# Graph attention: a second two-part fp16 tile per head, a fourth rectified row, and another order in the first head

## The diff under test

Tiles 2 and 6 of each head instead of tile 1 alone go in two fp16 halves, and four tiles instead of three get their leaky sum from ScalarE and a DMA. The low half of tile t - 3 is made in step t, between the two passes of a hard tile. The scaling of `Wh` for the fp16 products moves by one step, and the taking of finished columns (`take_enc`) to other steps. Before the first head, ScalarE serves the last x2 tile first and makes the first rectified row ahead of `wh_out`; VectorE's addition to the last x2 tile is put off; and the loads of the folded weights, `wv`, `v_row` and `w4` are issued later, with the row loads of heads 2 and 3 between them.

```diff
--- before.py
+++ after.py
@@ -31,8 +31,8 @@
 X_SCALE = 2.0 ** 11
 Y_SCALE = 2.0 ** 6
 TA = 6
-SPLIT = (1,)
-SOFT = (4, 7, 9)
+SPLIT = (2, 6)
+SOFT = (4, 6, 8, 10)
 AHEAD = 4
 WH_GAIN = 2.0 ** -9
 ED = 40
@@ -303,13 +303,14 @@
             return sum(u < t for u in SPLIT)
 
         hard = [s for s in range(2 * T) if s % T not in SOFT]
-        assert len(hard) % 4 == 0
+        soft_steps = [s for s in range(2 * T) if s % T in SOFT]
+        assert len(hard) % 2 == 0
 
         def score_buf(s):
 
             hh, t = divmod(s, T)
             if t in SOFT:
-                e = (hh + SOFT.index(t)) % 2
+                e = soft_steps.index(s) % 2
                 return E[:, e, :], nmax[:, 2 + e:3 + e]
             g = hard.index(s) % 2
             return G[:, g, :], nmax[:, g:g + 1]
@@ -433,10 +434,6 @@
                     sp.wait_ge(mask_ready, t - 1)
                 sp.dma_start(r_st[:, b, 0:N], adj[bass.ts(t, P), 0:N]).then_inc(ld_m[b], 16)
             tiles(sp, load_mask)
-            sp.wait_ge(x2T_ps, T)
-            sp.wait_ge(x2_kept, T)
-            sp.dma_start(w4, w4T.rearrange("(k p) d -> p k d", p=P)).then_inc(ld_mlp, 16)
-
             sp.wait_ge(ed_ready, T)
             sp.dma_start(scratch[:, 0, :], edrow[0:H, :]).then_inc(ed_stored, 16)
             sp.dma_start(scratch[:, 1, :], edrow[ED - H:ED, :]).then_inc(ed_stored, 16)
@@ -450,12 +447,19 @@
 
             sp.wait_ge(fold_stored[0], 16 * 3)
             sp.wait_ge(fold_stored[1], 16 * 2)
-            sp.wait_ge(wh_ps, T)
+            sp.wait_ge(d_used, 1)
+            load_d(2, 0)
+            sp.wait_ge(g_ready, T + TA)
             sp.dma_start(M32, folded[0:D, :].rearrange("(k p) d -> p k d", p=P)).then_inc(ld_fold, 16)
             sp.dma_start(w_row, folded[D:D + 1, :][0].partition_broadcast(P)).then_inc(ld_fold, 16)
+            sp.wait_ge(d_used, 2)
+            load_d(3, 1)
+            sp.wait_ge(g_ready, 2 * T + TA)
             sp.dma_start(wv, wvT.rearrange("(k p) d -> p k d", p=P)).then_inc(ld_qkv, 16)
             sp.dma_start(v_row, bv[0].partition_broadcast(P)).then_inc(ld_bv, 16)
-            with sp.Fori(1, H // 2) as hp:
+            sp.wait_ge(x2_kept, T)
+            sp.dma_start(w4, w4T.rearrange("(k p) d -> p k d", p=P)).then_inc(ld_mlp, 16)
+            with sp.Fori(2, H // 2) as hp:
                 sp.wait_ge(d_used, 2 * hp - 1)
                 load_d(2 * hp, 0)
                 sp.wait_ge(d_used, 2 * hp)
@@ -506,7 +510,7 @@
 
             for h in range(H):
                 for k in range(len(SOFT)):
-                    b = (h + k) % 2
+                    b = (h * len(SOFT) + k) % 2
                     pool.wait_ge(relu_part, len(SOFT) * h + k + 1)
                     nc.gpsimd.dma_start(E[:, b, :], drow[:, h % 2, 1, :], accum_op=ALU.add).then_inc(soft_landed[b], 16)
 
@@ -658,11 +662,10 @@
 
             tiles(act, project_out, 2)
             act.wait_ge(ay_done, T)
+            x2T_out(T - 1, 0)
             row_out(0)
-            x2T_out(T - 1, 0)
             row_out(1)
             row_out(2)
-            wh_out(T - 2, 1)
 
 
             def turned(s):
@@ -686,16 +689,20 @@
 
                 first = isinstance(hp, int) and hp == 0
                 hh, t = divmod(s, T)
-                k = SOFT.index(t)
-                u = hh * T + SOFT[0] if k == 2 else (hh - 1) * T + SOFT[k + 1]
+                i = soft_steps.index(s)
+                u = soft_steps[i - 2] if i >= 2 else soft_steps[i - 2] - 2 * T
                 if u >= 0 or not first:
                     act.wait_ge(p_ready, hp * 2 * T + u + 1)
                 if first and hh == 0:
                     act.wait_ge(row_ready, 2 * len(ROW))
                 else:
                     act.wait_ge(ld_d[hh], 16 * (hp + hh))
-                nc.scalar.activation(E[:, (hh + k) % 2, :], drow[:, hh, 0, :], ACT.Relu, scale=1.0 - LEAK,
+                nc.scalar.activation(E[:, i % 2, :], drow[:, hh, 0, :], ACT.Relu, scale=1.0 - LEAK,
                                      bias=es_pair[:, s:s + 1]).then_inc(relu_part, 1)
+
+            act.wait_ge(dve_g, 1)
+            leaky(0, SOFT[0])
+            wh_out(T - 2, 1)
 
             def exps(hp, ends=False):
                 first = isinstance(hp, int) and hp == 0
@@ -707,20 +714,20 @@
                     if not (first and s < 2):
                         act.wait_ge(pt_ps, n - 1)
                     if first and s == 1:
-                        act.wait_ge(pad_ready, 8)
+                        act.wait_ge(pad_ready, 7)
                     nc.scalar.activation(PR[s % 2][:, 0:N], src, ACT.Exp, scale=-1.0, bias=top).then_inc(p_ready, 1)
                     if first and s == 0:
                         wh_out(T - 1, 0)
                         act.wait_ge(wh_ready, T)
                     if not (first and s == 0):
                         take_pt(n - 1, (s - 1) % (2 * T))
-                    if t == 0:
+                    if t == 1:
                         h = 2 * hp + hh
                         if not (first and hh == 0):
                             act.wait_ge(o_done, (h - 1) * T + SPLIT[-1] + 1)
                         nc.scalar.activation(wh_parts[:, :, 1, 0:HD], Wh[:, :, bass.ts(h, 1), 0:HD].rearrange(
                             "p t h d -> p t (h d)"), ACT.Copy, scale=wh_sc[:, 0:1]).then_inc(wp_hi, 1)
-                    if t + AHEAD in SOFT:
+                    if t + AHEAD in SOFT and not (first and s == 0):
                         leaky(hp, s + AHEAD)
             exps(0)
             with act.Fori(1, H // 2) as hp:
@@ -1094,7 +1101,8 @@
                 layer_norm(ch, t, b, x2[:, b, :]).then_inc(x2_ready, 1)
                 assert ch.n == K1 - 1, ch.n
                 dve.wait_ge(x2_ready, t + 1)
-                v.tensor_tensor(r_x[:, t, :], x2[:, b, :], brow[:], ALU.add).then_inc(x2_kept, 1)
+                if before_end(t, 1):
+                    keep_x2(t, b)
                 v.memset(junk[:], 0.0).then_inc(dve_ln1, 1)
                 if at_least(t, 1):
                     x2T_low(t - 1, 1 - b)
@@ -1102,6 +1110,9 @@
                     logits(t - 2, b)
                 if at_least(t, 3):
                     take_ed(t - 3, 1 - b)
+
+            def keep_x2(t, b):
+                v.tensor_tensor(r_x[:, t, :], x2[:, b, :], brow[:], ALU.add).then_inc(x2_kept, 1)
 
             def x2T_low(t, b):
                 dve.wait_ge(x2T_hi, t + 1)
@@ -1147,7 +1158,7 @@
             dve.wait_ge(e_ready, 2 * T)
             dve.wait_ge(mask_ready, T)
             dve.wait_ge(pad_ready, 6)
-            KG = 1 + len(hard) + 2 * (3 + 1)
+            KG = 1 + len(hard) + 2 * (2 + 2 * len(SPLIT))
 
             def take_enc(ch, h, bank, t0, nt):
 
@@ -1191,12 +1202,16 @@
                     if first and s == 1:
                         dve.wait_ge(ed_stored, 16 * 2)
                         v.memset(PR1[:, N:NP], 0.0).then_inc(pad_ready, 1)
+                    if first and s == 3:
                         dve.wait_ge(ed_ps, T)
                         v.memset(ps[64:P, 7, :], 1.0).then_inc(pad_ready, 1)
+                    if first and s == T - 1:
+                        dve.wait_ge(x2_ready, T)
+                        keep_x2(T - 1, 0)
                     if t in SOFT:
-                        k = SOFT.index(t)
+                        i = soft_steps.index(s)
                         dve.wait_ge(g_ready, n)
-                        dve.wait_ge(soft_landed[(hh + k) % 2], 16 * (3 * hp + (hh * len(SOFT) + k) // 2 + 1))
+                        dve.wait_ge(soft_landed[i % 2], 16 * (len(SOFT) * hp + i // 2 + 1))
                     else:
                         i = hard.index(s)
                         u = hard[i - 2] if i >= 2 else hard[i - 2] - 2 * T
@@ -1204,30 +1219,33 @@
                             dve.wait_ge(p_ready, hp * 2 * T + u + 1)
                         ch(v.scalar_tensor_tensor(out=dst, in0=drow[:, hh, 0, :], scalar=es_pair[:, s:s + 1],
                                                   in1=drow[:, hh, 1, :], op0=ALU.add, op1=ALU.max))
+                    if t - 3 in SPLIT and t not in SOFT:
+                        turn_lo(hp, s - 3)
                     v.memset(junk[:], 0.0)
                     v.tensor_tensor_reduce(out=dst, in0=dst, in1=mask[:, t, :], scale=-1.0,
                                            scalar=BIG, op0=ALU.add, op1=ALU.min,
                                            accum_out=top).then_inc(g_ready, 1)
+                    if t - 3 in SPLIT and t in SOFT:
+                        turn_lo(hp, s - 3)
                     if t == T - 1:
                         dve.wait_ge(g_ready, n + 1)
                         v.memset(junk[:], 0.0).then_inc(d_used, 1)
-                    if t == 2:
+                    if t == 3:
                         dve.wait_ge(wp_hi, h + 1)
                         v.scalar_tensor_tensor(out=wh_parts[:, :, 0, 0:HD], in0=Wh[:, :, bass.ts(h, 1), 0:HD].rearrange(
```

(9 more changed lines are left out.)

## What the kernel has to compute

```python
Wh = jnp.einsum('nf,hfd->hnd', x, W)
e_src = jnp.einsum('hnd,hd->hn', Wh, a1)
e_dst = jnp.einsum('hnd,hd->hn', Wh, a2)
e = jax.nn.leaky_relu(e_src[:, :, None] + e_dst[:, None, :], 0.2)
e = jnp.where(adj[None] > 0, e, -9e15)
att = jax.nn.softmax(e, axis=-1)
h = jnp.einsum('hnm,hmd->hnd', att, Wh)
h = jax.nn.elu(h)
enc = jnp.transpose(h, (1, 0, 2)).reshape(x.shape[0], -1)
# then an MLP 512 -> 256 -> 128 -> 256 -> 512 on enc, residual, layer norm
```

## The kernel as it stood

| | |
|---|---|
| Median of 3 runs | 961.1 us (960.14 to 962.8) |
| Profiled execution, its own time | 961.43 us |
| Its span in the trace | 959.6 us |
| TensorE (PE) busy | 914.2 us, 95% |
| VectorE (DVE) busy | 702.4 us, 73% |
| ScalarE (ACT) busy | 445.5 us, 46% |
| Mean granted TensorE clock | 0.979 of full |
| One rectified row on ScalarE (L697), one exponential (L711) | 1.42 us each |
| `Wh`'s high half on ScalarE (L721) | 0.89 us |

### Profiler output for the unedited kernel

The page is one execution under the profiler, slowest core; times in us unless marked ns, Lnnn a source line. Parts: engine busy times, 40 slices in busy tenths (PEclk is TensorE's granted clock), DMA queues, the critical chain, the costliest instruction groups (busy, mean ns, idle before and its releaser), DMA issues.

```text
span 959.6 us, 16169 instructions
## 1 busy us (share of the span) xinstructions
PE 914.2 (95%) x6129; PEld 617.9 (64%) x6129; DVE 702.4 (73%) x1399; ACT 445.5 (46%) x445; POOL 40.2 (4%) x52
## 2 busy tenths in 40 slices
PE   5999999999999889999999999998998999999994
PEld 2444454444455589999999999994545665565541
DVE  5798975217556678999899988967696576776774
ACT  3672450110111278988988988975422212112110
POOL 0010000000000000000100100000000000000000
PEclk9999989999999879999999999999999999999996
DMA  9879020014220263434434333211000011121110
GB/s 356 346 165 344 32 86 2 0 34 156 67 78 29 70 183 96 81 103 103 88 87 102 82 100 63 58 29 58 0 1 1 31 41 42 40 80 40 43 50 17
DMA packets 23228, 81.14 MB, mean 85 GB/s; under 512 B 2611, under 2 KB 4019, under 8 KB 23182
## 3 DMA queue, kind: packets, MB, share of 16 engines
q1 hardware_dynamic: 19150, 61.00, 18.0%
q0 software_dynamic: 4032, 19.52, 10.4%
HBM read 57.08 MB, written 3.91 MB: 64 GB/s over the span
## 4 chain that ended last, share of the span: by engine, by line
PE 76%; DVE 10%; issue 5%; ACT 4%; DMA 3%; SPq 1%; ACTq 0%; POOL 0%; DVEq 0%
PE ps L1512 21%; PE ps L1460 17%; PE ps L1612 15%; PE ps L1629 9%; PE ps L1450 3%; DMA r_s<-in_adjT_dram 3%; PE ps L1659 2%; PE ps L1441 2%; PE ps L1432 1%; PE ps L1760 1%; DVE r_st L1173 1%; ACT r_st L679 1%; DVE bns L956 1%; PE ps L1682 1%; PE ps L1477 1%
## 5 line engine op out<-in xcount | busy, mean ns | idle before, releaser
L1612 PE MATMUL ps<-r_s,r_st 128*128 (+2 forms) x1760 | 200.5, 270 | 0.0
L1612 PEld LDWEIGHTS ps<-r_s,r_st 128*128 128x128 f32 (+1 forms) x1760 | 197.4, 189 | 0.9
L1208 DVE CUSTOM_DVE_ANT_0 r_at<-r_at,r_s 128x1354 f32<-128x1354 f32 x88 | 137.8, 1566 | 6.0 <-issue 3.1
L681 ACT ACTIVATE r_st<-ps 128x1408 f32<-128x1408 f32 x80 | 107.2, 1340 | 40.3 <-PE ps L1629 40.1
L1205 DVE SCALAR_TENSOR_TENSOR r_at<-r_at,es_pair 128x1354 f32<-128x1354 f32 x64 | 104.1, 1626 | 7.5 <-ACT r_at L711 3.4
L1512 PE MATMUL ps<-r_y,r_s 128*128 (+3 forms) x924 | 107.1, 277 | 0.8 <-DVE r_s L1326 0.8
L1512 PEld LDWEIGHTS ps<-r_y,r_s 128*128 128x128 f16 x924 | 69.0, 98 | 38.1 <-DVE r_s L1326 1.0
L1512 PE MATMUL ps<-r_at 128*128 128x512 f16 x363 | 82.7, 387 | 3.1 <-DVE r_at L1356 3.1
L1460 PE MATMUL ps<-r_xs,r_s 128*128 128x512 f16 x363 | 80.2, 385 | 0.0
L1460 PE MATMUL ps<-r_y,r_at 128*128 128x512 f16 x363 | 80.0, 379 | 0.0
L821 ACT ACTIVATE r_s<-r_s,nmax,k 128x1354 f32<-128x1354 f32 x11 | 16.7, 1516 | 119.3 <-DVE nmax L1351 119.3
(11 more groups left out here) (268 smaller groups left out, 1197.3 us busy)
## 6 DMA issues: line engine op xcount, KB each, us to landing
r_at<-r_at POOLq DMA_DIRECT2D x24, 677.0 KB, 5.3
r_st<-in_adj_dram SPq DMA_DIRECT2D x22, 677.0 KB, 4.0
r_at<-e_dst_rows SPq DMA_DIRECT2D x7, 1354.0 KB, 6.1
r_s<-in_adjT_dram SPq DMA_DIRECT2D x3, 2112.0 KB, 21.8
r_st<-in_adj_dram SPq DMA_DIRECT2D x6, 704.0 KB, 9.4
r_xs<-in_adj_dram SPq DMA_DIRECT2D x5, 704.0 KB, 10.7
r_y<-in_xT_dram SPq DMA_DIRECT2D x4, 704.0 KB, 11.7
out_dram<-r_x SPq DMA_DIRECT2D x10, 256.0 KB
```

Source lines behind the costliest of these rows:

```text
L681: nc.scalar.activation(PT[:, s % 2, :], src, ACT.Copy).then_inc(pt_ready, 1)
L1208: v.tensor_tensor_reduce(out=dst, in0=dst, in1=mask[:, t, :], scale=-1.0, scalar=BIG, op0=ALU.add, op1=ALU.min, accum_out=top).then_inc(g_ ...
L1612: last = mm(ps[0:w, bank, c0:c0 + HW], PT[:, s % 2, j * P:j * P + w], Wh[:, j, bass.ts(h, 1), :].rearrange("p h d -> p (h d)"), start=(j = ...
```

## Expected

TensorE was taken to bound the third step. The terms 7.2 + 2.2 + 1.3 + 1.0 - 0.5 gave 11.2 us saved, so 950 us, between 944.5 and 956, with a 0.88 chance of faster.

## On the chip

Change in run time: +1.2%.

The changed kernel takes 972.36 us (median of 6 runs, 971.63 to 973.65), the kernel before 961.84 us beside it: a ratio of 1.0121 (95% interval 1.0105 to 1.0137), slower by 11.6 us. The span of the profiled run is 970.4 us, against 959.6.

A forecast was written before the change was run, and what follows sets the result against it.

The forecast's parts named there:

- what TensorE saves: Each head: a second two-part tile takes 1.25 us off TensorE; 0.9 us remains after waits, 7.2 us over eight heads.
- the weight loads: Second and third heads: the moved weight loads may delay transfers, at a cost of 0.5 us.
- the waits for the low halves: Each head: twice as many TensorE waits for low halves, with both helpers tighter, cost 0.35 us more per head.
- the prediction's own strongest case against itself: First eight tiles: low half and extra row make VectorE and ScalarE the limit; heads 38.8 us, kernel about 964; slower 0.06.
- the first head: First head: gains of 2.2 us from a shorter wait, 1.3 us from an earlier start and 1 us from the clock.
- the shorter wait: First head: of TensorE's 3.13 us wait for ScalarE's second exponential, some 2.2 us go.
- the earlier start: Before the first head: the last x2 tile's addition and copy order free about 1.3 us earlier.
- the clock: First head: the shorter gap may raise TensorE's clock, 0.50 of full in this stretch; taken as 1 us.
- VectorE's 4.64 us wait: First head: VectorE's wait for the accumulating transfer lay beside a busy TensorE, so its end alone gains nothing.

## Looking back

### Why the prediction was wrong

Forecast were 950 us and faster, measured were 972.4 us and slower by 1.21% (1.05% to 1.37%). The main cause is that VectorE, which works in order, makes the fp16 low halves too late, for two reasons that were tested apart. Together they cost 20.4 us, and without them the same change takes 952.15 us, 0.91% less than the kernel before. Each such difference is taken from the ratios to the kernel before; from their 95% intervals an estimate is that it holds to within 2 to 3 us.

**Right: what TensorE saves.** The prediction took 2.40 - 1.15 = 1.25 us per head off TensorE for the second two-part tile, and 0.9 us net of waits, 7.2 us in all. With both reasons for lateness out of the way, a kernel with the second tile took 952.15 us and one without it 958.85: 6.7 us by the medians, 7.3 by the ratios. TensorE's busy time fell by 11.5 us in the changed kernel itself (914.2 to 902.7), though that holds the clock's effect as well.

**Wrong by a factor of 25: the weight loads.** The prediction said that loads moved into the second and third heads may delay transfers, and took 0.5 us. With these loads alone put back ahead of the heads the kernel took 960.33 us and not 972.4: 12.4 us by the ratios, 10.4 of them in those two heads of the traces. The failed step was to price the delay of a transfer by itself, and at 0.5 us. In the second head the transfer for the rectified tile 8 took 11.39 us beside the weight loads, 5.3 in the median; VectorE stood for 6.60 us; and the low half of tile 6, whose high half had been ready for 4.7 us, waited in VectorE's queue behind that, the mask pass of tile 8 and another leaky sum. TensorE stood for 4.5 us there and for 4.8 in the third head, and the granted clock was 0.96 and 0.92 over these heads.

How much of this is the delay and how much the low half behind it, two more kernels tell. The changed kernel with tile 2 alone in two parts had the same delay (the transfer took 10.63 us, VectorE stood for 6.42), and the loads cost 2.1 us per head instead of 5.3. So of the 5.3 us some 2.1 come with the delay alone, 4.2 in both heads where 0.5 were taken, and 3.2 with the second two-part tile, whose low half stands behind it. The kernel before with the loads as late took 960.75 us, no different from before, but there they were issued between two transfers, 4.4 us ahead of the next (393.81 and 398.24 us; in the changed kernel 0.2 us behind one), which then took 7.54 us, and VectorE stood for 2.85. So that run shows only that the loads are harmless at that moment.

**Wrong by a factor of five: the waits for the low halves.** The prediction took 0.35 us more per head. In undisturbed heads, those without loads in them, TensorE waited 1.6 and 2.4 us in turn, always at tile 2, where it had waited 0.34 in the mean: 1.65 us more. After a wait of 2.4 us the next transposes took 2.56 us instead of 1.37. The heads were 39.0 us in the mean, where 37.15 was expected. The failed step was to count VectorE's busy time in the head (34.6 of 38 us, so room enough) and not what stands directly ahead of the low half in its queue: 0.95 us for `Wh`'s low part, 1.57 us of mask and maximum, 1.55 us for the finished columns of the head before, 1.63 us of leaky sum. The change itself had moved the finished columns ahead of the low half, from step 5 to step 4. With them taken in step 5 again, and nothing else changed, the kernel took 964.42 us, 8.3 less by the ratios, and undisturbed heads 36.8 and 37.6. TensorE still waited 1.34 and 0.73 us there, so 0.7 us more per head than before: even with the order mended, 0.35 was too little. VectorE's work in a head was the same 34.6 us in both. So it was not its load, as the prediction's own strongest case against itself had it ("the limit in the first eight tiles", heads of 38.8 us, 964 us), though the length of the heads came out close to that.

**About right in the sum, by luck: the first head.** Forecast were 2.2 us for the shorter wait, 1.3 for the earlier start and 1.0 for the clock, and one head's 0.9 beside them: 5.4 us. At TensorE's step 0 of the second head the changed kernel was 6.3 us ahead. TensorE's wait for the second exponential fell from 3.13 to 1.73 us, so by 1.4. The products that come before it began 0.4 us earlier (328.82, from 329.20). The clock was far undersized: those products took 5.99 us and not 7.11, at a granted clock of 0.89 and not 0.73; and from 340 to 346 us it was 1.00 and not 0.50, so that the second group of transposes, the first weighing and the third group of transposes took 1.42, 2.64 and 1.37 us where they had taken 2.61, 4.79 and 2.52. That is 1.1 and 4.5 us. A new wait at the first low half, 2.26 us, took half of the latter back, and the second two-part tile gave its 1.25. Of these parts none was run alone. That VectorE's 4.64 us wait in the first head of the kernel before cost TensorE nothing agrees with its trace: from 343 to 375 us TensorE waits for nothing.

**The sum after the fact.** From the kernel before: -6.3 us to step 0 of the second head, +12.6 us in the two heads with the loads, +3.8 us in the four after them, -0.3 us in the last, and +1.0 us in the rest of the kernel, in all +10.8 us of span, as the two profiles have it.

### What to carry to other kernels

Before moving work onto an engine that feeds the bottleneck, write down what stands ahead of the result that the bottleneck waits for in that engine's queue, waits for transfers included; the share of busy time says nothing of this (34.6 us of work gave heads of 39.5 or of 36.8 us). A result that the bottleneck wants soon belongs ahead of work that nobody wants yet: 1.55 us of bookkeeping one step later gave back 8.3 us. Keep large loads away from a transfer with a result for the bottleneck queued behind it. And test such a move together with the rest of the change: late loads alone (960.75 us) and the rest of the change with early loads (960.33) each left the time where it was, and together they cost 1.2%.

### What the runs showed of the hardware

An accumulating transfer of 677 KB took 11.39 us beside a load of 1,024 KB and one of 256 KB issued on another queue 0.2 and 0.6 us after it, and 5.3 us in the median. With the first load issued 0.4 us ahead of it (tile 2 alone in two parts) it took 10.63 us, and with both issued 4.0 us and more ahead (the kernel before with late loads) 7.54. So the loads slow it down, whichever was issued first. The Trainium skill ("DMA: Bandwidth & Descriptors", section "Queues, rings and completion order") says that each DMA engine takes turns between the queues that have work, a packet at a time. The trace agrees in this much, that the earlier transfer did not keep its pace; the turns themselves no view here shows.

TensorE's granted clock fell after some short waits. In a head in which the only wait was 2.40 us it was 0.96 in the mean and 0.57 from 514 to 518 us, and eleven transposes ran in 2.56 us, as at the lower level of 1.2 GHz. After a wait of 1.59 us in the head before, the mean was 1.00 and they ran in 1.37. From the first fp16 product to the next weighing TensorE took 3.72 us after the longer wait (513.89 to 517.61), and 2.16 us for the same work at tile 6 of that head (528.55 to 530.71). So the wait of 2.4 us cost 4.0 us, and the one of 1.6 us cost 1.6.

The length of the wait alone does not decide it. At its first low half TensorE waited 2.25 or 2.26 us in the changed kernel and in three runs that differ from it elsewhere. From 346 to 352 us the clock then stayed at 1.00 in the changed kernel and with the loads put back, and was 0.72 with the finished columns taken later and 0.77 with the loads put back as well; the first head took 37.66 and 37.91 us in the one case, 39.26 and 39.14 in the other. With tile 2 alone in two parts, a wait of 1.90 us in the third head was followed by a clock of 0.57 from 428 to 432 us. So a difference of 1.5 us in one head between two traces can be the clock and no work of the change.
